# A graph layer and a routed expert layer: the graph chain one group earlier, its output by TensorE, units after six groups

## The diff under test

HEAD goes from seven groups to six, so the list of early units has 41 blocks for 49, and SyncE waits for all scatters after 36 units for 48. Of the 32 scatters of the remaining two groups 24 go out at once and 8 among the stores; before, it was 12 and 4 of 16. Every piece of the graph chain moves one group ahead on PE, ACT and DVE; on ACT the graph's square roots stand ahead of the copies of group 2's tokens. The graph's output reaches the 25 rows by four matmuls with the identity into PSUM and four additions, and the eight DMA copies go. The maximum of w2f moves to the end of group 4, that of w1f to group 5, and the weight scales ahead of the graph's mix. For group 0 the sums of places stand ahead of group 1's transposes on PE, and ahead of group 2's moments on DVE.

```diff
--- before.py
+++ after.py
@@ -41,7 +41,7 @@
 UNIT = HALVES * P
 UNROLL = 6
 IDS_LAG = 3
-HEAD = 7
+HEAD = 6
 SX = 11
 TABLE_MIN = "the table is made of minima with the largest expert"
 
@@ -85,9 +85,9 @@
     assert 2 < EARLY_PASSES < PASSES
     LISTS = 5
     V = LISTS * E
-    MOST = EARLY + E
+    MOST = (2 * HEAD * (S // (S // P)) * B + E * (UNIT - 1)) // UNIT
     ALL_BUT_ONE = (2 * LAST * (S // (S // P)) * B + E * (UNIT - 1)) // UNIT
-    assert HEAD == LAST and MOST < ALL_BUT_ONE < NU
+    assert HEAD == LAST - 1 and MOST < ALL_BUT_ONE < NU
 
     HSPLIT = HC * UNIT // 2
     HALF = B * SLOT // P
@@ -198,7 +198,6 @@
         member = sb("member", [P, NG])
         gsc = sb("gsc", [P, 4])
         gb2r = sb("gb2r", [1, NG * D])
-        gadd = sb("gadd", [NODES, B, D])
 
 
 
@@ -252,7 +251,7 @@
         w1_in = sem("w1_in")
         w2_in = sem("w2_in")
         b2_in = sem("b2_in")
-        gadd_in = sem("gadd_in")
+        gadd_done = sem("gadd_done")
         zeroed = sem("zeroed")
         ranks_consts = sem("ranks_consts")
         consts = sem("consts")
@@ -331,6 +330,9 @@
         def hidden_bank(n):
             return bank[n // 2 % 4][:, (n % 2) * 256:(n % 2) * 256 + HALF * P]
 
+        def pair_bank(j):
+            return bank[2 + j // 2][0:NODES, (j % 2) * 256:(j % 2) * 256 + HALF * D]
+
         def graph_bank(k):
             return bank[3 if k < 4 else 0][:, (k % 4) * P:(k % 4 + 1) * P] if k < 8 else bank[2][:, 256 + (k - 8) * P:256 + (k - 7) * P]
 
@@ -409,11 +411,6 @@
             sp.wait_ge(filled, 2)
             sp.dma_start(pool[E * CAP:E * CAP + UNIT, :].rearrange("(p a) w -> p (a w)", p=P), fill[:, :]
                          ).then_inc(padded, 16)
-            sp.wait_ge(gout_ready, 1)
-            for b in range(B):
-                p0 = SLOT * (b % BPH)
-                sp.dma_start(gadd[:, b, :], gout[p0:p0 + NODES, b // BPH, :]).then_inc(gadd_in, 16)
-
             sp.wait_ge(table_ready, 1)
             sp.dma_start(b2_all[:, :], b2.rearrange("(o e) d -> o (e d)", o=1).to_broadcast([P, E * D])).then_inc(b2_in, 16)
 
@@ -558,7 +555,7 @@
             send(HEAD - 1, 1, range(B - OVER, B))
 
             late = [(g, which, b) for g in range(HEAD, NS) for which in range(2) for b in range(B)]
-            at_once = 12 + B * 2 * (NS - HEAD - 1)
+            at_once = 24
 
             def late_send():
                 g, which, b = late.pop(0)
@@ -668,6 +665,9 @@
                     weight_parts()
                     root(g)
                 first_norm(g)
+                if g == 2:
+                    gnn_roots()
+                    fusion_exp()
                 copy_tokens(g, 0)
                 if g == 0:
                     root(1)
@@ -677,10 +677,7 @@
                 first_part(g)
                 if g + 2 < LAST:
                     root(g + 2)
-                if g == 2:
-                    gnn_roots()
-                    fusion_exp()
-                if g == 5:
+                if g == 4:
                     gnn_hidden()
                     fold()
             act.wait_ge(gates_in, 1)
@@ -866,9 +863,12 @@
                      gout_ready)
 
             def gnn_add():
-                ve.wait_ge(gadd_in, 16 * B)
+                ve.wait_ge(gadd_done, 1)
                 ve.wait_ge(x_in[LAST], 16)
-                after(ve.tensor_tensor(res[0:NODES, LAST], res[0:NODES, LAST], gadd[:, :, :], ALU.add))
+                for j in range(BPH):
+                    to = res[0:NODES, LAST, j:B:BPH]
+                    ins = ve.tensor_tensor(to, to, pair_bank(j).rearrange("p (h d) -> p h d", h=HALF), ALU.add)
+                after(ins)
 
 
             def stat(g, b):
@@ -942,10 +942,12 @@
 
             def weight_maxima():
                 ve.wait_ge(folded, 1)
+                ve.tensor_reduce(wmax[:, 1:2], b1T[:, :], AX_X, ALU.max, apply_absolute_value=True)
+                tell(ve.tensor_reduce(wmax[:, 0:1], w1f[:, :], AX_X, ALU.max, apply_absolute_value=True), wmax_ready)
+
+            def second_maximum():
                 ve.wait_ge(w2_in, 16 * E // 2)
-                ve.tensor_reduce(wmax[:, 0:1], w1f[:, :], AX_X, ALU.max, apply_absolute_value=True)
-                ve.tensor_reduce(wmax[:, 1:2], b1T[:, :], AX_X, ALU.max, apply_absolute_value=True)
-                tell(ve.tensor_reduce(wmax[:, 2:3], w2f[:, :], AX_X, ALU.max, apply_absolute_value=True), wmax_ready)
+                after(ve.tensor_reduce(wmax[:, 2:3], w2f[:, :], AX_X, ALU.max, apply_absolute_value=True))
 
             def weight_top():
 
@@ -1016,10 +1018,14 @@
                     ins = meanwhile()
                 if ins is not None:
                     after(ins)
+                if g == 0:
+                    second_part(g)
+                    places(g)
                 if g + 2 < LAST:
                     both_moments(g + 2)
-                second_part(g)
-                places(g)
+                if g > 0:
+                    second_part(g)
+                    places(g)
                 if g + 2 < LAST:
                     both_norms(g + 2)
                 if g == 0:
@@ -1028,20 +1034,22 @@
                 if g == 1:
                     fusion_max()
                     gnn_degrees()
-                if g == 2:
                     gnn_finish()
                     gnn_scale()
+                if g == 2:
+                    gnn_transposed()
                 if g == 3:
-                    gnn_transposed()
-                if g == 4:
                     hidden_bias()
                     gnn_inputs()
-                if g == LAST - 1:
+                if g == 4:
+                    second_maximum()
+                if g == 5:
                     gnn_support()
                     weight_maxima()
-                    gnn_mix()
+                if g == LAST - 1:
                     weight_top()
                     weight_scales()
+                    gnn_mix()
                     gnn_add()
                     all_stats(LAST)
                     both_moments(LAST)
@@ -1052,7 +1060,7 @@
             ve.wait_ge(filled, 3)
             ve.tensor_copy(ct_i[0:1, :], base[0:1, NS, :])
             ve.tensor_tensor(runs_i[:, 0, :], base[:, HEAD, :], less[:, 0, :], ALU.subtract)
-            after(ve.tensor_tensor(runs_i[:, 1:4, :], base[:, HEAD - 1:NS + 1, :], less[:, 1:2, :].to_broadcast([P, 3, E]), ALU.subtract))
+            after(ve.tensor_tensor(runs_i[:, 1:4, :], base[:, HEAD:NS + 1, :], less[:, 1:2, :].to_broadcast([P, 3, E]), ALU.subtract))
             after(ve.tensor_scalar(runs_i[:, :, :], runs_i[:, :, :], UNIT.bit_length() - 1, None, ALU.logical_shift_right))
             after(ve.tensor_copy(runs[:, :, :], runs_i[:, :, :]))
             ve.tensor_copy(done_by[:, 5, :], runs[:, 3, :])
@@ -1227,6 +1235,13 @@
                     if k % 4 == 3 or k == K - 1:
                         mm.then_inc(go_done, 1)
 
+            def gnn_down():
+
+                pe.wait_ge(gout_ready, 1)
+                for j in range(BPH):
+                    mm = pe.matmul(pair_bank(j), ident[:, SLOT * j:SLOT * j + NODES], gout[:, :, :], start=True, stop=True)
+                mm.then_inc(gadd_done, 1)
+
             def turn_tokens(g, h):
 
                 if g > 0:
@@ -1280,11 +1295,13 @@
             for g in range(NS):
                 if g == LAST:
                     ranks(g - 1)
-                    gnn_last()
                     weight_top()
+                    gnn_down()
+                if g == 1:
+                    ranks(g - 1)
                 turn_tokens(g, 0)
                 turn_tokens(g, 1)
-                if 0 < g < LAST:
+                if 1 < g < LAST:
                     ranks(g - 1)
                 if g == 0:
                     pe.wait_ge(router_in, 32)
@@ -1293,18 +1310,20 @@
                     pe.wait_ge(small_in, 16 * 4)
                     pe.wait_ge(zeroed, 3)
                     pe.transpose(bank[3][:, 0:P], stage[:, :], ident[:, :]).then_inc(stage_T, 1)
+                if g == 2:
+                    gnn_turn()
                 if g == 3:
-                    gnn_turn()
-                if g == 4:
                     gnn_first()
                     pe.wait_ge(w1_in, 16)
                     pe.wait_ge(cols_ready, 1)
                     folded_bias()
-                if g == 5:
+                if g == 4:
                     pe.wait_ge(gw_in, 16 * 6)
                     gnn_hidden()
+                if g == 5:
+                    gnn_second()
                 if g == LAST - 1:
-                    gnn_second()
+                    gnn_last()
             ranks(LAST)
```

## The computation

```python
def graph_conv(x, adj, W, b):
    A = adj + eye(n)
    deg = sum(A, -1); dinv = where(deg == 0, 0, deg ** -0.5)
    return relu((dinv[:, :, None] * A * dinv[:, None, :]) @ (x @ W) + b)

# x: (8, 1024, 128); five node groups among the first 25 nodes of each batch
def graph_layer(x, adj):               # of layernorm(x)
    for g, idx in enumerate(GROUPS):
        h = graph_conv(x[:, idx], adj[:, idx][:, :, idx], W1[g], b1[g])
        fused[:, idx] += softmax(fusion_w)[g] * graph_conv(h, ..., W2[g], b2[g])

def expert_layer(x):                   # of layernorm(x), 8192 tokens, 8 experts, top 2
    top_p, top_idx = top_k(softmax(xt @ Wr + br), 2)
    y[e] = gelu((xn * ln_g[e] + ln_b[e]) @ W1[e] + b1[e]) @ W2[e] + b2[e]
    return sum of the two chosen y, weighted by top_p / sum(top_p)

x = x + graph_layer(layernorm(x), adj)
x = x + expert_layer(layernorm(x))
```

## The kernel as it stood

| | |
|---|---|
| median of 3 runs | 434.65 us (429.82 to 435.21) |
| the profiled execution | 432.6 us, span 430.7 us |
| PE busy | 296.7 us, 69% |
| DVE busy | 334.1 us, 78% |
| ACT busy | 291.4 us, 68% |
| GpSimd busy | 284.2 us, 66% |
| scatters into the pool | 128, 1029 ns each |
| scatters of results | 142, 1044 ns each |

### Profiler output for the unedited kernel

How to read it: one execution, slowest core, us unless ns; L and a number is a source line. 1 busy time by engine, 2 the same in 40 slices (tenths; PEclk the granted TensorE clock), 3 DMA queues, 4 the chain that set the end, 5 groups by cost and what they waited for, 6 DMA issues and landing times.

```text
span 430.7 us, 9772 instructions
## 1 busy us (share of the span) xinstructions
PE 296.7 (69%) x2442; PEld 250.5 (58%) x2443; DVE 334.1 (78%) x901; ACT 291.4 (68%) x607; POOL 284.2 (66%) x302
## 2 busy tenths in 40 slices
PE   0564264999497506138779899999999999996000
PEld 0452253898295304027668788888988988985000
DVE  6666947806049759729688889999999999998995
ACT  2574394536930078039588989989999989989660
POOL 2015677777777778776777667777777777786600
PEclk9999999955757555559899999999999999999555
DMA  6899111111111111164554344444444444459989
GB/s 181 217 299 310 40 51 50 54 46 49 55 51 49 58 51 44 49 147 106 125 112 100 82 92 103 98 92 98 92 98 98 98 98 98 92 80 321 337 238 292
DMA packets 101953, 51.16 MB, mean 119 GB/s; under 512 B 64332, under 2 KB 96538, under 8 KB 101926
## 3 DMA queue, kind: packets, MB, share of 16 engines
q1 hardware_dynamic: 93286, 33.99, 33.2%
q0 software_dynamic: 8640, 16.87, 13.2%
HBM read 19.18 MB, written 23.14 MB: 98 GB/s over the span
## 4 chain that ended last, share of the span: by engine, by line
SPq 44%; DVE 19%; PE 17%; issue 9%; DMA 6%; ACT 3%; POOL 0%; POOLq 0%; ACTq 0%; DVEq 0%
SPq L451 21%; SPq L437 10%; SPq L462 8%; PE bank L1239 4%; PE hidden L1248 3%; DVE stats L877 3%; PE hidden L1267 3%; PE hidden L1217 2%; DMA kept<-pool 2%; PE hidden L1206 2%; PE hidden L1226 2%; PE hidden L1225 1%; SPq L472 1%; DMA picked<-shared,kept 1%; DMA rows<-picked 1%
## 5 line engine op out<-in xcount | busy, mean ns | idle before, releaser
L583 POOL DMA_INDIRECT picked<-shared,kept x142 | 148.2, 1044 | 52.3 <-issue 45.9
L533 POOL DMA_INDIRECT pool<-rows,pos x128 | 131.8, 1029 | 64.3 <-issue 36.6
L1333 PE MATMUL hidden<-shared,w1p 128*128 128x256 f16 x852 | 109.2, 276 | 15.9 <-DMA shared<-pool 14.5
L1351 PE MATMUL bank<-w2p,shared 128*128 x568 | 106.6, 274 | 2.0 <-DVE shared L1114 2.0
L1333 PEld LDWEIGHTS hidden<-shared,w1p 128*128 x852 | 80.7, 99 | 33.6 <-issue 23.0
L1356 PE MATMUL bank<-w2p,shared 128*128 x568 | 90.8, 220 | 0.0
L699 ACT ACTIVATE hidden<-hidden,b1T,scl 128x256 f32<-128x256 f32 x142 | 70.5, 533 | 18.4 <-PE hidden L1333 17.4
L699 ACT ACTIVATE shared<-hidden,b1T,scl 128x256 f32<-128x256 f32 x142 | 72.4, 567 | 0.0
L1239 PE MATMUL bank<-ident,xt 128*128 128x128 f32 x64 | 22.8, 460 | 58.1 <-ACT xt L625 58.1
L1351 PEld LDWEIGHTS bank<-w2p,shared 128*128 128x128 f16 x568 | 55.9, 98 | 8.4 <-issue 2.7
L1356 PEld LDWEIGHTS bank<-w2p,shared 128*128 128x128 f16 x568 | 55.7, 98 | 2.5 <-issue 0.4
(11 more groups left out here) (212 smaller groups left out, 375.4 us busy)
## 6 DMA issues: line engine op xcount, KB each, us to landing
res<-in_x_dram SPq DMA_DIRECT2D x8, 512.0 KB, 6.1
rows<-picked SPq DMA_DIRECT2D x8, 512.0 KB, 7.9
out_dram<-res SPq DMA_DIRECT2D x16, 256.0 KB, 4.3
picked<-shared,kept POOLq DMA_INDIRECT x142
w1f<-in_L_ffn_W_dram SPq DMA_DIRECT2D x1, 2048.0 KB, 12.2
w2f<-in_L_ffn_W_dram SPq DMA_DIRECT2D x4, 512.0 KB, 10.6
pool<-rows,pos POOLq DMA_INDIRECT x128, 2.4
w1f<-picked SPq DMA_DIRECT2D x4, 512.0 KB, 6.0
```

Source lines behind the costliest of these rows:

```text
L533: po.indirect_dma_start(pool, bass.IndirectOffsetOnAxis(ap=pos[:, g, b, which:which + 1], axis=0), rows[:, g, b, :], None).then_inc(landed ...
L583: po.indirect_dma_start(picked, bass.IndirectOffsetOnAxis(ap=kept[:, n, a:a + 1], axis=0), ob[:, n, a, :], None, bounds_check=2 * N - 1, o ...
L1333: mm = pe.matmul(o, w1p[:, bass.ds(w + (2 * c + wa) * P, P)], bT[:, k, xa, :], start=(m == 0), stop=(m == 2))
L1351: return pe.matmul(o[:, a * UNIT:(a + 1) * UNIT], hp[:, n % 3, 0, s], w2p[:, bass.ds(w + 2 * c * P, 2 * P)], start=(c == 0 and a == 0), st ...
```

## Forecast, written ahead of the run

One chain through eight groups, graph layer and weight scales binds until the table; then PE, ACT and DVE share 71 blocks. 8 us less, 5 us lost, net 3 us at the table: 431 us, range 424 to 437.

## Measured

Change in run time: -0.64%.

The kernel after takes 427.64 us (median of 20 runs, 425.47 to 431.19), the kernel before 430.87 us (20 runs, the three shown ahead among them). The ratio is 0.9936 with a 95% interval of 0.9911 to 0.9960: 2 to 4 us, or 0.4 to 0.9%, faster.

A forecast was written before the change was run, and what follows sets the result against it.

The forecast's parts named there:

- The table of units: End of the first part: once the scatters come some 20 us earlier, the table alone decides the first load; net 3 us earlier.
- The copies' way is 5 us shorter: Graph output to its rows: eight copies, issued from 147.7 and landed at 155.1 us, give way to four matmuls; 5 us less.
- The term that was too small: Four matmuls that replace the eight copies of the graph output: estimated at 2.5 us.
- From group 6's logits to the graph sum 8 us less: Chain before the table: 26 us for 34, with the copies and second graph product out and the weight scales added.
- The weight scales: Placed ahead of the graph mix, they add 3 to 4 us to the chain before the table.
- group 6's logits come 5 us later: First part: second product ahead of them, ACT waiting for graph degrees, group 1 2 us later; 5 us lost after one group's advance.
- The first load must be freed of 16 scatters, or the scatters hold it: First block's load: table and scatters ended nearly together; a six-group wait drops 16 scatters of about 1.3 us, some 20 us.
- Nothing changes per unit: Loop after the table: PE, ACT and DVE share 71 blocks at about 3 us each, unchanged.
- The eight sends fit into GpSimd's idle time: Loop's stores on GpSimd: the doubled sends among them fit into its idle time.
- The feared way to end slower: Wait for graph degrees delays every later group by its full 9 us, and stores behind eight sends hold the first blocks; 439 us.

## Afterwards

### Why the prediction came out nearly right, and where it missed

The main cause of the gain is the way of the graph's output. Four matmuls with the identity bring it to its 25 rows in place of eight small copies by DMA, and the time from the start of the output's last sum to its addition into the rows falls from 9.4 to 9.8 us to 5.9 to 6.1 us. This alone, in the old kernel, gave a ratio of 0.9946 (0.9898 to 0.9994); the whole change gave 0.9936 (0.9911 to 0.9960); the whole change with the copies put back gave 1.0000 (0.9954 to 1.0046). The prediction was 431 us from a median of 434.65, 0.8% less; measured were 427.64 against 430.87 us, 0.75% less by the medians.

That the size fits is in part luck. The prediction took 8 us off the way from group 6's logits to the graph sum and gave 5 us back for later logits, 3 us net. Both terms were too large by about as much: in the two traces compared below they are 5.7 and 3.0 us, 2.7 us net. And it shared the gain out among the pieces, where the runs give nearly all of it to the output.

- **The table of units (the blocks of 256 rows that the second part works off) decides, and it comes 3 us earlier: about right.** In the traces whose 64 products of the folded bias take 10.3 to 11.0 us, the cast that writes the table starts at 180.9 us with the chain moved and the output by TensorE (two traces) and at 182.4 to 183.5 us in the old chain with the copies (three traces): 1.5 to 2.6 us. The measured times differ by a little more than that; the interval reaches down to 1.7 us.
- **The copies' way is 5 us shorter: mis-sized.** From the start of the last sum of the graph's output to the addition into the rows it became 3.3 to 3.9 us shorter. The term that was too small is that of the matmuls: 3.4 to 3.6 us, where 2.5 us were estimated with no row named for it. In the three traces with 3.6 us the granted clock was 0.50 meanwhile, the lower level of 1.2 GHz. On the copies, the Trainium skill ("SBUF — State Buffer", The DMA setup-cost knee) says that every transfer pays a nearly fixed 2 us or so, mostly for its completion. The trace of before agrees: the last copy went out at 152.2 us, was issued in 0.7 us and landed 2.2 us after that; the other seven issues in a row came before it.
- **From group 6's logits to the graph sum 8 us less: mis-sized.** It was 34.9 us before (121.5 to 156.4 us) and 29.2 us with the graph chain and its output changed and the seven-group order kept (124.5 to 153.8 us), 5.7 us less. 3.7 us of that are the output's. The weight scales, which now come ahead of the graph's mix, took 3.1 us (140.0 to 143.1 us), as estimated. What the sum left out is the mix itself: before, eight of its ten scalings ran under the last product; now all ten run behind the scales (143.5 to 146.2 us), after the last product's end at 138.5 us.
- **Against it, group 6's logits come 5 us later: the sign held, the size was 2.6 to 4.4 us** (124.0 to 125.3 us in the three traces with the moved chain and ordinary products, against 120.9 to 121.5 us with the old chain). So what the advance of the graph chain brings by itself, the other 2.0 us of the point above, does not pay for this delay. With the copies put back the advanced chain writes its table no earlier than the old one (183.9 us against 182.4 to 183.5 us), and the time is unchanged.
- **The first load must be freed of 16 scatters, or the scatters hold it: not needed.** With the seven-group wait kept and the graph chain changed, the first load went out 1.3 us after a table that was 2.6 us earlier, the same distance as before, and the ratio was 0.9922 (0.9877 to 0.9967), as good as with six groups. There the first scatter went out at 25.3 us for 30.2, with group 0's sums of places put first, and the seventh group's last at 177.9 us for 183.0. The prediction had not counted this earlier start. With the six-group order alone the ratio was 1.0027 (0.9991 to 1.0062). Whether the scatters would hold the load without the earlier start no run shows.
- **Nothing changes per unit: not shown to be wrong.** In the two profiled runs a unit took 2.707 us before and 2.643 us after, which would be 2.8 us over 44 units. But over the traces of eight kernels the unit's time lay between 2.643 and 2.707 us without regard to the change; the two fastest are the kernel after and the one with the copies put back, which gained nothing. From 255 to 390 us the chain runs through SyncE's loads in the kernel before and through the matmuls in the kernel after; their times a unit differ by 2.4%.
- **The eight sends fit into GpSimd's idle time: not so.** GpSimd issues stores back to back at the loop's start, and with the six-group order alone four sends more put unit 8's stores 3.9 us later. No cost of that can be told from that kernel's times; the last paragraph of this part has a trace that may show one.
- **The feared way to end slower**, graph degrees delaying every later group by 9 us to 439 us, began as told. Group 2's routing started at 57.0 us for 48.7, 8.3 us later. By group 3 it was 4.3 us (70.6 us for 66.2), since the graph's scaling ran under the wait and no longer stood behind group 2.

A reserve lies elsewhere. In the steps of units 4 to 11 SyncE writes one block of padding rows beside each load. With these writes moved to the time in which the table is computed, the kernel before gained 4 us (426.56 us, ratio 0.9910, 0.9874 to 0.9947) and the kernel after nothing (428.76 us). In both the first load then goes out 3.9 us after the table, for 1.3 us. But in the kernel after SyncE waited 6.1 us for stores from 196 to 260 us, for 2.4 us in the other, and lost 3.2 us at units 17 and 18. Its stores come later behind eight sends than behind four; that this is the whole difference is not shown.

### What to carry to other kernels

When a chain ends in several small copies from SBUF to SBUF that only shift partitions, count their issues and the last one's landing as one term, and compare it with a matmul by a slice of the identity and an addition out of PSUM: here 9.8 us became 6. Moving work earlier in such a chain can cost as much as it frees, here 2.0 us freed for 2.6 to 4.4 us of delay; test the moved order and the removed wait apart. And where two runs of one kernel differ by more than the change, one pair of traces can show the gain in the wrong stage: compare the same mark over several traces.

### What was not expected of the hardware

The same 64 products (128x128 weights, one column) took 10.3 to 11.0 us in six traces and 13.4 us in two, also where the instructions around them are the same, as in the kernel after and the one with the graph chain alone changed. In the long ones all weight loads take 332 to 333 ns; in the other a part takes 192 ns. The loads (ns: shortest, median, longest) in the kernel after:

```profile
L1282 PEld LDWEIGHTS hidden<-cols,w1f x64: 332/333/333, 74.8 to 88.2; 128*128 128x128 f32 x64
```

and in the kernel with the graph chain alone:

```profile
L1282 PEld LDWEIGHTS hidden<-cols,w1f x64: 192/333/333, 74.3 to 85.1; 128*128 128x128 f32 x64
```

The Trainium skill ("TensorE: Matmul & The Clock Gate", What's actually happening) says that how many matmuls run at the lower level, 1.2 GHz, differs from run to run of one kernel. In these traces the number of weight loads of 332 to 333 ns differs likewise, but that these ran at the lower level is not shown: the row of the granted clock speaks against it. In the kernel after, from 75 to 90 us (us, PE busy, PEld busy, DVE, ACT, POOL, granted clock, DMA share, GB/s):

```profile
75.00:90.00 15.00, 15.00 (x72) 15.00 (x72) 2.58 (x9) 3.69 (x10) 10.72 (x12) 1.00 0.17 54
```

The clock reads 1.00 while every load takes 332 to 333 ns; in the kernel with the graph chain alone it reads 0.57 in the same stretch, where a part takes 192 ns. A high mean clock of a run can thus go with slower matmuls: both traces with 13.4 us have a mean granted clock of 0.865 or more, and the six others 0.857 or less. Of the 20 runs of the kernel after, the three with 0.865 or more have a median of 429.4 us, the other 17 one of 427.2 us.
